# A softmax chain spread over 19 slots of two blocks, and a mixer chain split in two

**Profile.** One profiled execution on the slowest core, in us unless ns is written; L12 is line 12 of the kernel. 1 busy time (PEld: TensorE's weight loads), 2 busy tenths in 40 slices (PEclk: granted clock), 3 DMA queues, 4 the chain that ended last, 5 costly groups with the idle time before them and its releaser, 6 DMA issues.

```text
span 1252.9 us, 17030 instructions
## 1 busy us (share of the span) xinstructions
PE 1076.7 (86%) x4803; PEld 830.7 (66%) x4803; DVE 799.9 (64%) x1874; ACT 616.8 (49%) x1134; POOL 554.3 (44%) x467
## 2 busy tenths in 40 slices
PE   5999878897889877668999999999999961999982
PEld 4777656566667655444878787777878741888761
DVE  4999857977777663538437474564736533777764
ACT  3888755555555541026443444444444420777760
POOL 1777736645674552022213534334243332355560
PEclk9999899999989897659999999999999995999995
DMA  7930186665656644010664655646466412577645
GB/s 252 424 137 0 58 283 218 212 203 185 232 202 201 199 139 155 1 68 17 235 219 158 214 185 198 232 153 215 159 221 222 139 52 86 215 254 241 229 153 210
DMA packets 65951, 224.79 MB, mean 179 GB/s; under 512 B 12177, under 2 KB 13873, under 8 KB 59634
## 3 DMA queue, kind: packets, MB, share of 16 engines
q1 hardware_dynamic: 60338, 211.82, 48.9%
q0 software_dynamic: 4992, 10.36, 2.3%
q10 hardware_dynamic: 576, 2.10, 0.4%
HBM read 185.80 MB, written 38.45 MB: 179 GB/s over the span
## 4 chain that ended last, share of the span: by engine, by line
PE 54%; DVE 16%; issue 12%; POOL 10%; DMA 4%; ACT 3%; SPq 0%; DVEq 0%; POOLq 0%; ACTq 0%
PE ps L258 13%; PE ps L260 13%; PE ps L259 13%; POOL scratch_y L1743 3%; DVE t_al L247 3%; POOL t_al L247 2%; DVE t_acc L1159 2%; POOL t_lg L1645 2%; PE ps L668 2%; PE ps L546 2%; PE ps L669 2%; PE ps L636 2%; DMA t_raw<-in_adjt 2%; ACT t_ah L239 1%; DVE t_acc L1156 1%
## 5 line engine op out<-in xcount | busy, mean ns | idle before, releaser
L247 DVE TENSOR_TENSOR t_al<-t_raw,t_ah 128x1024 fp32r<-128x1024 f32 x192 | 258.8, 1355 | 198.7 <-ACT t_ah L239 198.5
L239 ACT ACTIVATE t_ah<-t_raw 128x1024 fp32r<-128x1024 f32 x256 | 267.7, 1055 | 238.9 <-PE ps L260 198.8
L247 POOL TENSOR_TENSOR t_al<-t_raw,t_ah 128x1024 fp32r<-128x1024 f32 x64 | 164.7, 2574 | 343.0 <-ACT t_ah L239 343.0
L258 PE MATMUL ps<-t_ah,t_x0h 128*128 128x512 f32 x256 | 122.2, 477 | 10.0 <-DVE t_al L247 5.5
L1743 POOL DMA_INDIRECT scratch_y<-t_yo,t_idx x92 | 88.7, 964 | 82.1 <-ACT t_yo L1047 60.5
L258 PE MATMUL ps<-t_ah,t_x2h 128*128 128x512 f32 x256 | 115.2, 450 | 3.2 <-issue 3.2
L259 PE MATMUL ps<-t_al,t_x0h 128*128 128x512 f32 x256 | 105.2, 411 | 0.0
L260 PE MATMUL ps<-t_ah,t_x0l 128*128 128x512 f32 x256 | 105.2, 411 | 0.0
L260 PE MATMUL ps<-t_ah,t_x2l 128*128 128x512 f32 x256 | 100.8, 394 | 0.0
L258 PE MATMUL ps<-t_ah,t_xnh 128*128 128x512 f32 x256 | 100.7, 393 | 0.0
L259 PE MATMUL ps<-t_al,t_x2h 128*128 128x512 f32 x256 | 100.4, 392 | 0.0
(11 more groups left out here) (329 smaller groups left out, 2337.5 us busy)
## 6 DMA issues: line engine op xcount, KB each, us to landing
t_raw<-in_adjt SPq DMA_DIRECT2D x256, 512.0 KB, 3.5
t_wbuf<-scratch_weights SPq DMA_DIRECT2D x23, 1028.0 KB, 5.2
scratch_slots<-t_zi SPq DMA_DIRECT2D x16, 1056.0 KB, 25.3
scratch_weights<-t_wst SPq DMA_DIRECT2D x8, 1028.0 KB, 5.9
t_xr<-scratch_slots SPq DMA_DIRECT2D x23, 264.0 KB, 4.8
t_hin<-in_hin SPq DMA_DIRECT2D x1, 2336.0 KB
t_res<-in_xt SPq DMA_DIRECT2D x1, 2048.0 KB, 17.8
t_m1raw<-in_m SPq DMA_DIRECT2D x8, 256.0 KB, 6.0
```

The source lines that it names most:

```text
L239: nc.scalar.activation(ah[:, s, :], raw[:, s, :], ACT.Copy).then_inc(sem("rounded"), 1)
L247: which.tensor_tensor(al[:, s, :], raw[:, s, :], ah[:, s, :].bitcast(F32), ALU.subtract).then_inc(lo_sem(u), 1)
L258: nc.tensor.matmul(o, wh, mh, start=start, stop=False)
```

**Timings so far.**

| what | before |
|---|---|
| median of three runs | 1256.45 us (1251.37 to 1256.45) |
| profiled execution: its time, its span | 1254.59 us, 1252.9 us |
| busy share of the span: PE, DVE, ACT, POOL | 86%, 64%, 49%, 44% |
| matmuls of the first pass (L258, `t_x0h`), first and last start | 147.8 and 462.4 us |
| busy in 260 to 300 us: PE, DVE, ACT, POOL | 33.70, 31.12, 21.58, 24.03 us |
| granted TensorE clock in 260 to 300 us; in 500 to 520 us | 0.96; 0.62 |
| DMA in 260 to 300 us | 207 GB/s, share 0.61 |
| a split on DVE and on POOL (L247), mean | 1355 ns; 2574 ns |
| mixer, from its first step to the first matmul of the next stage | 491.5 to 553.6 us |

**Computes.**

```python
x = x + relu(adj @ xg + node @ b)              # xg, node: from layernorm(x)
# slice attention on h = layernorm(x)
sw = softmax((xm @ W_slice.T + b_slice) / temp)     # 8 heads, 64 slices, over the slices
st = einsum('bhnc,bhng->bhgc', fx, sw) / (sw.sum(2) + 1e-05)[..., None]
# mixer on the 64 slices
dt  = softplus(dt + dt_bias)                   # step sizes
xBC = silu(conv3(xBC) + conv_b)                # causal convolution, three taps
dA  = exp(dt * -exp(A_log))                    # what the scan keeps
h   = h * dA_t + dBx_t;  y_t = h @ C_t         # forward and backward scan
out = gated_norm(y, z) @ out_w.T
x = x + einsum('bhgc,bhng->bhnc', out, sw) @ out_w.T + out_b
```

**Modification.** In the first pass the slots of `post1` are moved apart, up to slot 18; slots 16 to 18 fall into the first three units of the block after the next one, so that up to two blocks' chains stand in one unit. The loops of the pass are unrolled. VectorE's apply step now waits for the sums of the block before (it overwrites what they read). VectorE's slots other than 0 stand behind its split (before: slots 0 and 2 stood ahead of it). In the mixer the steps from `dt_neg` to `scan` count on a semaphore of their own, `keep`, and stand among the convolution's taps and the sigmoid, in an order by time steps t that is the same on all engines; the product of the step `spread` goes to another bank (6 for 5).

```diff
+        KEEP = ["dt_neg", "dt_exp", "dt_plus", "dt_ln", "dt", "dt_a", "dt_a_min", "keep", "spread", "keep_ps", "scan"]
...
+        POST1 = 18
+        def rounds(ib, u):
+            return [(u + NU * k, ib - 1 - k) for k in (1, 0) if u + NU * k <= POST1 and 0 <= ib - 1 - k < NB]
...
             # PE
-                if slot == 0:
+                if slot == 1:
                     pe.wait_ge(sem("x1_ok"), b + 1)
-                if slot == 3:
+                if slot == 5:
                     pe.wait_ge(sem("lb_xn"), b + 1)
-                if 4 <= slot < 8:
-                    q = slot - 4
+                if 6 <= slot < 10:
+                    q = slot - 6
-                if 11 <= slot < 15:
-                    q = slot - 11
+                if 13 <= slot < 17:
+                    q = slot - 13
...
-            pass1(0, True)
-            with pe.Fori(1, NB) as ib:
-                pass1(ib, False)
-            for slot in range(NU):
-                post1(slot, NB - 1)
+                    for slot, b in rounds(ib, u):
+                        post1(slot, b)
+            for ib in (NB, NB + 1):
+                for u in range(NU):
+                    for slot, b in rounds(ib, u):
+                        post1(slot, b)
...
             # DVE
-                if slot == 1:
+                if slot == 2:
                     dve.wait_ge(sem("x1n_ps"), b + 1)
                     ln_stats(dve, b + NB, lambda q: ps[:, 2, q * P:(q + 1) * P], "ln")
-                if slot == 2:
+                if slot == 3:
                     ln_newton(dve, b + NB, "ln", ve[:], r0[:], r1[:], r2[:], rs[:])
+                    if b > 0:
+                        dve.wait_ge(sem("sums_ps"), TB * b)
                     ln_apply(lambda q: ps[:, 2, q * P:(q + 1) * P], lambda q: xn_n[:, q, 0:D], rs, "lb_xn")
-                if 5 <= slot < 9:
+                if 7 <= slot < 11:
-                if 8 <= slot < 12:
+                if 10 <= slot < 14:
-                if slot == 15:
+                if slot == 18:
...
-                    if u in (0, 2) and not first:
-                        post1(u, ib - 1)
-                    if u + LEAD < NU or not last:
-                        split_rest(dve, nc.vector, *nxt)
-                    if u not in (0, 2) and not first:
-                        post1(u, ib - 1)
+                    if u == 0:
+                        for slot, b in rounds(ib, u):
+                            post1(slot, b)
+                    if u + LEAD < NU or ib < NB - 1:
+                        split_rest(dve, nc.vector, *after(ib, u, LEAD))
+                    if u > 0:
+                        for slot, b in rounds(ib, u):
+                            post1(slot, b)
...
             # POOL: the subtraction of the maximum, the multiplication by 1/sum
-                if 6 <= slot < 10:
+                if 8 <= slot < 12:
-                if 9 <= slot < 13:
+                if 11 <= slot < 15:
...
             # mixer, ACT
+                if t == 23:
+                    keep_after(act, "dt_neg")
+                    keep_done(nc.scalar.activation(dtn, dtn, ACT.Exp, scale=-1.0))
+                if t == 24:
+                    keep_after(act, "dt_plus")
+                    keep_done(nc.scalar.activation(dtl, dtn, ACT.Ln))
+                    act.wait_ge(sem("gate_step"), 1)
+                    nc.scalar.activation(ze[0:64, :], ps[0:64, 4, :], ACT.Exp, scale=-1.0).then_inc(sem("gate_step"), 1)
+                if t == 25:
+                    keep_after(act, "dt_a_min")
+                    keep_done(nc.scalar.activation(dta, dta, ACT.Exp, scale=-1.0))
+                    mixer_after(act, "tap2")
+                    nc.scalar.activation(xe[:, 0:4, :], xc[:, 0:4, :], ACT.Exp, scale=-1.0)
...
             # mixer, DVE: step sizes among the taps (t 22 to 24), decay (26), scan (29), gate (30), mix (33)
+                if t == 26:
+                    keep_after(dve, "keep")
+                    nc.vector.memset(mix, 0.0)
+                    keep_done(nc.vector.tensor_tensor(decay, ...))
+                if t == 29:
...
+                    keep_after(dve, "keep_ps")
+                    keep_done(nc.vector.tensor_tensor_scan(scan.rearrange("p h t -> p (h t)"), ps[:, 6, :], rperm, 0.0,
+                                                           ALU.mult, ALU.add))
```

More of the change, by code:

```diff
@@ L184, in build_network @@
         MIXER = ["den", "rden", "norm", "slices_ps", "slices", "st_ps", "st", "in_ps", "pad", "tap0", "tap1", "tap2",
-                 "exp", "plus", "recip", "silu", "x_ps", "dt_neg", "dt_exp", "dt_plus", "dt_ln", "dt", "dt_a", "dt_a_min",
-                 "keep", "spread", "keep_ps", "scan", "skip", "xdt", "y_ps", "y",
+                 "exp", "plus", "recip", "silu", "x_ps", "mix", "xdt", "y_ps", "y",
                  "gated_raw", "square", "ms", "ms_ln", "ms_guess", "ms_n1", "ms_n2", "ms_root", "gated", "gated_ps",
                  "ygt", "ot_ps", "ott", "msl_ps", "msl"]
+        KEEP = ["dt_neg", "dt_exp", "dt_plus", "dt_ln", "dt", "dt_a", "dt_a_min", "keep", "spread", "keep_ps", "scan"]
         def mixer_after(eng, step):
@@ L194, in mixer_done, with keep_after, keep_done @@
             ins.then_inc(sem("mixer"), 1)
+        def keep_after(eng, step):
+            eng.wait_ge(sem("keep"), KEEP.index(step) + 1)
+        def keep_done(ins):
+            ins.then_inc(sem("keep"), 1)
         def pairs(b):
@@ L548, in post1 @@
                     last.then_inc(sem("sums_ps"), 1)
-            def pass1(ib, first):
+            for ib in range(NB):
                 for u in range(NU):
                     s = u % RING
-                    if first:
+                    if ib == 0:
                         pe.wait_ge(sem("x0_rest"), UJ * (u + 1))
@@ L560, in pass1 @@
                     last.then_inc(sem("unit_used"), 1)
-                    if not first:
-                        post1(u, ib - 1)
-            pass1(0, True)
-            with pe.Fori(1, NB) as ib:
-                pass1(ib, False)
-            for slot in range(NU):
-                post1(slot, NB - 1)
[L571 to L626, removed]
@@ L627, in _, with mixer_pe @@
-            mixer_done(last)
+                    for slot, b in rounds(ib, u):
[4 more added lines that the diff above has]
+                        post1(slot, b)
+            def mixer_pe(t):
+                if t == 18:
+                    mixer_after(pe, "norm")
+                    for hb in range(HB):
+                        nc.tensor.transpose(ps[:, 2, hb * P:(hb + 1) * P], tn[:, hb, :], ident[:])
+                    for hb in range(HB):
+                        last = nc.tensor.matmul(ps[0:1, 3, hb * P:(hb + 1) * P], hrr[:, hb:hb + 1], ident[:], start=True, stop=True)
+                    mixer_done(last)
+                if t == 20:
+                    pe.wait_ge(sem("mixer_in"), 16 * 13)
+                    mixer_after(pe, "slices")
+                    for h in range(HEADS):
+                        o = HP * (h % 2)
+                        dst = ps[o:o + HP, 0, (h // 2) * G:(h // 2 + 1) * G]
+                        nc.tensor.matmul(dst, wfxt[:, h * HP:(h + 1) * HP], slices_t[:, h * G:(h + 1) * G], start=True, stop=False)
+                        last = nc.tensor.matmul(dst, bfx[0:1, h * HP:(h + 1) * HP], rrow[0:1, h * G:(h + 1) * G],
+                                                start=False, stop=True)
+                    mixer_done(last)
+                if t == 21:
+                    mixer_after(pe, "st")
+                    for m in range(6):
+                        w, c = (P, DI + m * P) if m < 4 else (64, 2 * DI + (m - 4) * 64)
+                        for kb in range(4):
+                            nc.tensor.matmul(ps[0:w, 2, m * 64:(m + 1) * 64], hin[:, kb, c:c + w], st_t[:, kb, 0:64],
+                                             start=(kb == 0), stop=(kb == 3))
+                    for kb in range(4):
+                        last = nc.tensor.matmul(ps[:, 3, 0:16], st_t[:, kb, :], hin[:, kb, NIN - 16:NIN], start=(kb == 0), stop=(kb == 3))
+                    mixer_done(last)
+                    for kb in range(4):
+                        last = nc.tensor.matmul(ps[0:64, 4, :], st_t[:, kb, 0:64], hin[:, kb, 0:DI], start=(kb == 0), stop=(kb == 3))
+                    last.then_inc(sem("gate_step"), 1)
+                if t == 27:
+                    keep_after(pe, "spread")
+                    keep_done(nc.tensor.matmul(ps[:, 6, :], sameside, decay.rearrange("p h t -> p (h t)"), start=True, stop=True))
+                if t == 32:
+                    mixer_after(pe, "silu")
+                    for mb in range(4):
+                        nc.tensor.transpose(ps[:, 2, mb * P:(mb + 1) * P], xtd[:, mb, :], ident[:])
+                    nc.tensor.matmul(ps[:, 7, 0:64], bt[0:64, :], ct[0:64, :], start=True, stop=True)
+                    for mb in range(4):
```

(190 more changed lines are left out.)

170 lines of the change are left out of this document (113 added, 57 removed).

**Estimate beforehand.** TensorE, standing still for the softmax chain of the block before, was taken as the bound. From 1256 us, 34 us for the first pass (37 less 3 for residual waits) and 3 us for the mixer gave 1219 us, range 1202 to 1239 us.

**Outcome.** New time over old: 1.0126, so slower.

The changed kernel took 1272.19 us (median, 1268.86 to 1272.27), the kernel before 1255.58 us beside it. The ratio is 1.0126, with a 95% interval of [1.0108, 1.0143]: some 16 us slower, where 1219 us was forecast. (A unit's load is 512 KB, 16 of them a block, not the 1 MB that is told of the kernel before.)

The account below looks back on a forecast made before the run.

Parts of the forecast that it names:

- The first stall: TensorE's 2.45 us wait per block for VectorE's normalised rows; one more unit of matmuls (1.4 us) would remove over half.
- The second stall: TensorE's 2.49 us wait per block for GpSimd's softmax weights; moving GpSimd's 2.57 us split would remove about all of it.
- The clock: Lower clock behind stalls in the first pass: six slow products after each of two stalls, 2.4 us a block, 17 us.
- the 57 us: The most to gain in the first pass: 40 us of stalls in seven blocks and 17 us of clock.
- The tightness of VectorE: VectorE, busy 31 us in 40, gets tight at 34 us a block; a third of the 57 us left standing.
- The strongest way to be slower: VectorE's splits delayed behind shifted work, plus fetch gaps: 14 us net loss, 1270 us; slower by over 0.5%: chance 0.03.
- fetch gaps of unrolled code: Part of the slower case: unrolled code adds fetch gaps; with late splits, 2 us a block more than the stalls removed.
- The mixer: Step-size chain of 6.2 us between gate and mix leaves the path; about half its VectorE work stays before the mix: 3 us saved.

**Why the prediction was wrong.**

**The main cause.** The change put VectorE's Newton steps and apply (which make the normalised rows) behind its split of the next unit; the kernel before had them ahead of it. With this order alone turned back, the changed kernel took 1255.06 us in place of 1272.19 us: 17 us, the whole net loss. In each block TensorE waited 5.35 us for the normalised rows instead of 2.45 us. Part of this is plain queueing, 2.3 us of rounding and split between ScalarE's guess and the Newton steps. The other part is that the Newton steps, moved there, met GpSimd's split: a step of 0.16 us took 2.3 us. With GpSimd held back until the apply was done, the kernel took 1260.51 us, so 11.7 of the 17 us came back with the collision gone. The kernel before bore a collision too (a split of VectorE took 2.4 to 2.7 us beside GpSimd's in six of the seven blocks, in place of 1.2 us), so 11.7 us are what it is worth to be rid of it, and not what the move added.

**The first stall.** The prediction gave the wait for the normalised rows one more unit of matmuls, six products, between the transposes of x1 and those of the rows, so that over half of the wait would go. This step failed. It took the chain between the transposes as fixed and moved it against TensorE. The unit was there, but the chain did not stay: from the end of the first transposes to the end of the apply it took 6.5 us before (426.44 to 432.97) and 10.8 us after (403.92 to 414.70). Slots are places in queues; a step that moves to a later slot stands behind the work of that unit. In the new place statistics followed a sum update, and the apply followed a split that itself waits for ScalarE.

**The second stall.** The prediction moved GpSimd's split from between the subtractions and the first multiplication of the softmax to ahead of the first subtraction, and counted on about the whole wait for the weights. This failed too. TensorE waited 20.7 us for the weights in the seven overlapped blocks before and 23.4 us after. The place was read wrongly: before, the split stood between the second and the third subtraction, so it was in the chain before and after. The maximum that the first subtraction needs was ready before the split began (422.15 and 423.00 us), so the split in front now delayed the first subtraction, where before it had delayed the third. With the subtraction put first, the chain from the first maximum to the first weights was 11.4 us, against 11.8 us before: four subtractions, a split and a multiplication in a row, in whichever order.

**The clock** was forecast to give 17 us back, by six slow products behind each of two stalls in a block. The stalls did not go, so this gain could not come: the granted clock per 40 us (180 to 460 us) was 0.91 to 0.96 before and 0.87 to 0.97 after. Nor did the slow products, 0.43 us apart, stand behind every stall: in the seven blocks of the kernel before there are eight or nine such stretches, not fourteen. (Of the 57 us that were taken as the most to gain, two thirds are 38, not 37; nothing hangs on it.)

**The tightness of VectorE was priced as a third of the gain.** It was more. With the order turned back and ScalarE's guess moved behind its next rounding, TensorE waited 1.12 us for the apply and 1.81 us for the split behind it, 2.93 us in all, as much as the 0.5 us for x1 and 2.45 us for the rows in the kernel before. TensorE needs both from one queue at about the same time, and whichever goes first makes the other late. So even the mended pass gained nothing: 1252 to 1255 us, where the new mixer on the old pass took 1251.5 us. Loads cut to an eighth did not free it either: 4 us less, with the same split waits.

**The strongest way to be slower** named the right queue, but the wrong victim: there VectorE's splits were to come late behind the shifted work. In the changed kernel the shifted work came late behind the splits, and TensorE waited 0.1 us for splits (such waits, 14.5 us of them, came in when the order was turned back). Its other half, fetch gaps of unrolled code, is not there: the kernel before with its loops unrolled took 1256.65 us, ratio 1.001. That its 1270 us lie next to the 1272.19 us measured is luck.

**The mixer** was right: 3 us were forecast, and the new mixer alone on the kernel before gave a ratio of 0.9975 [0.9959, 0.999], 3 us. Of the 6.2 us taken off the path, VectorE's part came back ahead of the gate: 1.22 us of scan, 1.0 us of decay and memset.

What stays open: which order of VectorE's and GpSimd's work, if any, lets the pass run faster than its 40 us a block; a shorter softmax chain on GpSimd, or one kept clear of VectorE's splits, was not tried.

**What to carry to other kernels.**

Before a step is moved to a later slot, write down what then stands ahead of it in its own engine's queue, and what that work waits for; a slot gained on TensorE is worth nothing if the chain grows by two. When several steps must come out of one in-order engine at the same time, sum the waits of all of them: a wait that goes at one consumer and comes back at the next is no gain. Look at which instruction of GpSimd runs at the new time, since a tiny VectorE step can last as long as it does.

**What the runs showed of the hardware that was not expected.**

A VectorE instruction on 128x4 numbers in SBUF took 2.30 us when it started 0.15 us into a GpSimd split of 2.43 us, and 0.16 us in the median; keeping the two apart gave back 11.7 us over seven blocks. In turn, GpSimd's steps on 128x512 numbers took 1.95 to 2.03 us when they began during a split of VectorE, and 1.03 to 1.05 us otherwise (35 and 21 steps of the kernel before). Cutting the adjacency loads of seven blocks to an eighth changed the kernel before by a ratio of only 0.9983 [0.9968, 0.9999].
